# A decoder layer in full precision: the loop over head groups written out, the output weights' low part split over two engines, pass 0's softmax tail moved

## The diff under test

The hardware loop becomes Python code written out for all eight groups, on every engine. The first half of the heads of `wo_low` is written by GpSimd, the other half by VectorE right after `wo_high`, with a semaphore of its own. In pass 0 VectorE does `values_low` before `shift`, and pass 0's `sums` and `normalise_probs` come in pass 1 after its second `times_cos`.

```diff
-        def over_groups(eng, iteration, finish):
-            for c in range(CHUNKS):
-                iteration(c, 0, c, c == 0, False)
-            with eng.Fori(1, G - 1) as g:
+        def over_groups(iteration, finish):
+            for g in range(G):
                 for c in range(CHUNKS):
-                    iteration(g * CHUNKS + c, g, c, False, False)
-            for c in range(CHUNKS):
-                iteration(ALL - CHUNKS + c, G - 1, c, False, True)
+                    iteration(g * CHUNKS + c, g, c, g == 0 and c == 0, g == G - 1)
             finish(ALL)
...
             def load_wqkv(g):
                 sp.wait_ge(wo_low_done, g)
+                sp.wait_ge(wo_low_rest_done, g)
...
-            with sp.Fori(2, G) as g:
+            for g in range(2, G):
                 load_wqkv(g)
                 load_wo(g)
...
                     if c == 0:
                         pe.wait_ge(wo_low_done, g)
+                        pe.wait_ge(wo_low_rest_done, g)
                     if c == 1:
                         pe.wait_ge(wo_low_done, g + 1)
+                        pe.wait_ge(wo_low_rest_done, g + 1)
...
                 v.tensor_copy(wo_high[:, :, :], stage_wo).then_inc(wo_high_done, 1)
 
+                dve.wait_ge(wo_high_done, g + 1)
+                low(wo_low[:, 2:REP, :], stage_wo[:, 2:REP, :], wo_high[:, 2:REP, :].bitcast(F32))\
+                    .then_inc(wo_low_rest_done, 1)
...
                 times_cos(n, c, 1)
                 if last_of_group:
                     split_w_high(g + 1, n, 1)
+                if n == 1:
+                    sums(0)
+                    normalise_probs(0)
...
+                if first:
+                    values_low(n, first)
                 shift(n)
                 if not first:
...
                     mixed_low(m, 2)
-                values_low(n, first)
+                    values_low(n, first)
...
-                sums(n)
-                normalise_probs(n)
+                if not first:
+                    sums(n)
+                    normalise_probs(n)
...
-                gp.tensor_tensor(wo_low[:, :, :], stage_wo, wo_high[:, :, :].bitcast(F32),
+                gp.tensor_tensor(wo_low[:, 0:2, :], stage_wo[:, 0:2, :], wo_high[:, 0:2, :].bitcast(F32),
                                  ALU.subtract).then_inc(wo_low_done, 1)
```

More of the change, by code:

```diff
@@ L169, in decoder_layer @@
         wo_high_done, wo_low_done = sem("wo_high_done"), sem("wo_low_done")
+        wo_low_rest_done = sem("wo_low_rest_done")
         projected = sem("projected")
@@ L390, in attention_a @@
             def attention_a(m):
-                if not isinstance(m, int) or m >= 1:
+                if m >= 1:
                     pe.wait_ge(o_low_done, 4 * m)
@@ L610, in finish @@
                 score_x(0)
-            over_groups(pe, iteration, finish)
+            over_groups(iteration, finish)
             for s in range(1, STEPS):
@@ L653, in swap @@
                 act.wait_ge(projected, PROJ_TILES * n + j + 1)
-                if not isinstance(n, int) or ROPE_TILES * n + j >= 2:
+                if ROPE_TILES * n + j >= 2:
                     act.wait_ge(rotated, ROPE_TILES * n + j - 1)
@@ L678, in mixed_high @@
                 act.wait_ge(mixed, 4 * m + r + 1)
-                if r >= 2 or not isinstance(m, int) or m >= 1:
+                if r >= 2 or m >= 1:
                     act.wait_ge(out_projected, 4 * m + r - 1)
@@ L799, in finish @@
                 mixed_high(m, 3)
-            over_groups(act, iteration, finish)
+            over_groups(iteration, finish)
             for s in range(1, STEPS):
@@ L947, in stats_landed @@
                 dve.wait_ge(norm_step[k], 2 * t + 1)
-                if not isinstance(t, int) or t >= 1:
+                if t >= 1:
                     dve.wait_ge(rstd_done[k], t)
@@ L1070, in iteration @@
                 m, mc = n - 1, (c - 1) % CHUNKS
-                first_group = isinstance(g, int) and g == 0
+                first_group = g == 0
                 last_chunk = last_group and c == CHUNKS - 1
@@ L1142, in finish @@
                 dve.wait_ge(routing_zeroed, 1)
-            over_groups(dve, iteration, finish)
+            over_groups(iteration, finish)
             for s in range(1, STEPS):
@@ L1225, in iteration @@
                     split_wo_low(g)
-                if isinstance(g, int) and g == 0:
+                if g == 0:
                     add_bias(c)
-            over_groups(pool, iteration, lambda n: None)
+            over_groups(iteration, lambda n: None)
             pool.wait_ge(projected, ALL * PROJ_TILES)
```

## The computation

```python
H, G, D = (NUM_Q_HEADS, NUM_KV_GROUPS, HEAD_SIZE)      # 32, 8, 128
q = (x @ Wq).reshape(B, T, H, D).transpose(0, 2, 1, 3)
k = (x @ Wk).reshape(B, T, G, D).transpose(0, 2, 1, 3)
v = (x @ Wv).reshape(B, T, G, D).transpose(0, 2, 1, 3)
q = _apply_rope(q, cos, sin)
k = _apply_rope(k, cos, sin)
scores = jnp.einsum('bgrtd,bgsd->bgrts', qg, k) * D ** (-0.5)
scores = jnp.where(causal, scores, -jnp.inf)
probs = jax.nn.softmax(scores, axis=-1)
out = jnp.einsum('bgrts,bgsd->bgrtd', probs, v)
return out @ Wo + bo
```

## Where the time went without the edit

| what | value |
|---|---|
| median of 3 runs (lowest to highest) | 1306.45 us (1306.27 to 1306.65) |
| the profiled execution's own time, and its span | 1306.59 us, 1304.8 us |
| busy: PE, DVE, POOL, ACT | 1221.5, 836.5, 661.8, 566.3 us |
| instructions executed | 25965 |
| chain that ended last: PE, issue, POOL, DVE | 60%, 16%, 12%, 9% |
| L1189 POOL wo_low, x8 | 36.8 us, 4601 ns each |
| instruction queue of the DMA | 91 packets, 1.49 MB |
| mean granted clock of TensorE | 0.97 |

### One profiled run, no edit

The page is one execution under the profiler, slowest core; times in us unless marked ns, Lnnn a source line. Parts: engine busy times, 40 slices in busy tenths (PEclk is TensorE's granted clock), DMA queues, the critical chain, the costliest instruction groups (busy, mean ns, idle before and its releaser), DMA issues.

```text
span 1304.8 us, 25965 instructions
## 1 busy us (share of the span) xinstructions
PE 1221.5 (94%) x9952; PEld 1018.8 (78%) x9952; DVE 836.5 (64%) x1397; ACT 566.3 (43%) x994; POOL 661.8 (51%) x626
## 2 busy tenths in 40 slices
PE   7799999989998999999998999899999999788875
PEld 6688888878887888878887888688888887666664
DVE  6557665656566655746574657566666558889983
ACT  4444444424443444444443444244444445355552
POOL 5855844344435353635364543444364433367774
PEclk9899999989999999989999999899999999889996
DMA  6100110010000010001000100000000002011110
GB/s 223 51 2 1 37 49 1 1 34 14 36 1 34 1 49 1 8 27 49 1 1 34 49 1 1 34 30 20 1 33 1 1 1 69 26 35 60 51 40 35
DMA packets 12927, 37.26 MB, mean 29 GB/s; under 512 B 2784, under 2 KB 3424, under 8 KB 10896
## 3 DMA queue, kind: packets, MB, share of 16 engines
q1 hardware_dynamic: 12816, 35.61, 7.9%
HBM read 31.41 MB, written 4.19 MB: 27 GB/s over the span
## 4 chain that ended last, share of the span: by engine, by line
PE 60%; issue 16%; POOL 12%; DVE 9%; ACT 2%; DMA 0%; POOLq 0%; SPq 0%; DVEq 0%; ACTq 0%
PE ps L337 10%; PE ps L338 10%; PE ps L339 10%; PE ps L371 7%; PE ps L373 6%; PE ps L372 6%; PE ps L385 4%; POOL swapped L1196 4%; POOL q_rot L1204 3%; POOL wo_low L1189 2%; PE ps L348 1%; PE ps L361 1%; PE ps L362 1%; DVE stats L942 1%; ACT pt L642 1%
## 5 line engine op out<-in xcount | busy, mean ns | idle before, releaser
L1196 POOL TENSOR_TENSOR swapped<-swapped,const 128x512 f32<-128x512 f32 x160 | 206.5, 1291 | 376.4 <-ACT swapped L642 373.3
L642 ACT ACTIVATE swapped<-ps 64x512 f32<-64x512 f32 x320 | 189.8, 593 | 431.4 <-PE ps L339 400.7
L337 PE MATMUL ps<-x_high,w_high 128*128 128x512 f32 x768 | 308.3, 401 | 12.7 <-DVE v_low L832 5.9
L338 PE MATMUL ps<-x_low,w_high 128*128 128x512 f32 x768 | 305.2, 397 | 15.2 <-issue 15.2
L873 DVE TENSOR_TENSOR by_cos<-ps,const 128x512 f32<-128x512 f32 x160 | 110.7, 692 | 305.3 <-ACT swapped L642 255.2
L339 PE MATMUL ps<-x_high,w_low 128*128 128x512 f32 x768 | 305.2, 397 | 0.0
L371 PE MATMUL ps<-wo_high,o_high 128*128 128x512 f32 x512 | 204.0, 398 | 0.9
L373 PE MATMUL ps<-wo_high,o_low 128*128 128x512 f32 x512 | 199.5, 390 | 0.0
L372 PE MATMUL ps<-wo_low,o_high 128*128 128x512 f32 x512 | 199.4, 389 | 0.0
L339 PEld LDWEIGHTS ps<-x_high,w_low 128*128 128x128 f32 x768 | 147.8, 192 | 47.4 <-issue 16.2
L337 PEld LDWEIGHTS ps<-x_high,w_high 128*128 128x128 f32 x768 | 148.1, 193 | 45.5 <-issue 7.5
(11 more groups left out here) (106 smaller groups left out, 1778.5 us busy)
## 6 DMA issues: line engine op xcount, KB each, us to landing
stage<-in_wqkv SPq DMA_DIRECT2D x7, 1536.0 KB, 6.6
stage<-in_wo SPq DMA_DIRECT2D x8, 1024.0 KB, 4.8
ctx_t<-in_ctx SPq DMA_DIRECT2D x16, 256.0 KB, 2.8
out<-final SPq DMA_DIRECT2D x16, 256.0 KB, 2.1
resid<-in_x SPq DMA_DIRECT2D x3, 1024.0 KB, 12.8
stage<-in_wqkv SPq DMA_DIRECT2D x1, 1280.0 KB, 8.7
resid<-in_x SPq DMA_DIRECT2D x4, 256.0 KB, 4.2
raw_w<-in_f_w SPq DMA_DIRECT2D x1, 1024.0 KB
```

Source lines behind the costliest of these rows:

```text
L337: mm(acc, w_high[:, k, cols], x_high[:, k, tok], start=(k == 0), stop=False)
L338: mm(acc, w_high[:, k, cols], x_low[:, k, tok], start=False, stop=False)
L642: return nc.scalar.activation(dst, src, ACT.Copy)
L1196: gp.tensor_tensor(part, part, sin.unsqueeze(1).to_broadcast([P, 8, T]), ALU.mult)\
```

## On the chip

Change in run time: -3.0%.

The changed kernel takes 1267.75 us (median of 4 runs, 1262.77 to 1269.57); the kernel before, run beside it, 1306.51 us. The ratio is 0.9697, 95% interval 0.9667 to 0.9728: 38.8 us less by the medians.

The account below looks back on a forecast made before the run. TensorE was taken to bound the attention stage, so only its waits or lower clock could pay. Loop 34 us, pass 0 4 us and output weights 1 us summed to 39 us, giving 1267 us, range 1259 to 1280.

Parts of the forecast that it names:

- TensorE's five jumps back: Loop over groups: writing it out removes 20.6 us of TensorE idle time and about 13 us of lost clock, 34 us in all.
- 13 us for the lower clock: After the hardware loop's five back edges: estimated 5 x 2.7 us lost to lower clock, from one window showing 2.8 us.
- The stall belongs to the jump back, not to the weights: Boundary into group 7, straight code with a weight load under way: TensorE busy 10.00 of 10 us, so the jump stalls.
- Pass 0: TensorE's 5.9 us wait for v_low at pass 1's start mostly goes; later exponential returns some: 3 to 5 us, 4 taken.
- The output weights' second half: Low part of the output weights: the half added to VectorE fits in its slack.
- Output weights: Low part: halving GpSimd's 4.6 us instruction frees it for next rotations; q_rot waits total 2.5 us; at most 2, 1 taken.
- The way to the other side: Written-out code of five engines, loaded all the time, stalls TensorE when late: about 1312 us; chance of slower 0.02.

## Review

### Why the prediction was right, and which of its terms missed

Forecast was 1267 us (1259 to 1280), as the sum of 34 us from the loop, 4 us from pass 0 and 1 us from the output weights. Measured was 1267.75 us.

**The main cause: TensorE's five jumps back.** The forecast took 20.6 us of TensorE standing with no releaser, in five pairs, for the price of the loop's jumps, and added 13 us for the lower clock after them. The passes that follow a jump took 199.71 us in sum before and take 165.23 us now, 34.5 us less. With the loop alone written out the kernel took 1272.96 us beside 1306.55 us for the kernel before; with the loop put back in the changed kernel it took 1300.14 us. With the loop written out on TensorE alone, 1274.88 us: nearly all of it is one engine's jump. The idle gaps are 20.6 us of the 34.5; the other 13.9 us are mostly matmuls at the lower clock, of which the trace shows 57 starting 0.43 us apart in place of 0.23, thus 11.4 us. Another 1.6 us belong to the ten gaps themselves: close matmuls start 0.23 us apart though one takes 0.39, so a gap costs 0.16 us more than its idle time. The forecast's 13 us for the clock came out well in part by luck: it took 2.7 us for each of the five jumps (13.5 in sum), from one window behind one of them, but the trace has 14, 8, 14, 8 and 13 slow matmuls behind them, which is 2.8 us at most and 1.6 us at least.

**The stall belongs to the jump back, not to the weights.** That was argued from the boundary into the last group, straight code already, where a weight load runs and TensorE is busy 10.00 us of 10. It held as far as whether there is a stall at all: with straight code the load and the code stream go side by side and TensorE doesn't wait. But the load was not innocent of the stall's length. With the loops kept and the load of the output weights merely held back until TensorE had done two tiles of the new group, the longer gap went from 3.0 to 1.6 us and the kernel took 1297.43 us, beside 1306.55. In the trace the second of the two instruction packets of a jump starts only as that load ends, 4.4 to 5.1 us after the first; with the load held back it starts 3.0 to 3.2 us after it. The boundary in straight code could not show this: there an instruction packet runs beside a load too, but TensorE does not stand meanwhile. That it has its code ahead of time there is the likely reason, which no run tests. This step was right in its verdict and too simple in its reason.

The Trainium skill, Advanced Engine Details and Errata, under Control Flow Timing, gives about 51 ns for a branch that is always taken and about 108 ns for a compare and branch. The trace differs for what the kernel pays: the two gaps at one jump are 3.9 to 4.4 us together, and the clock's part comes on top. Here the price of the jump is not the branch but the wait for what comes after it.

**Pass 0: the mechanism was right, and part of its gain was lost elsewhere.** The forecast was that doing the low part of v (v_low) ahead of the shift of the scores removes most of a wait of 5.9 us, and that a late exponential gives some back: 3 to 5 us, 4 taken. Pass 1 became 2.5 us shorter. The wait for v_low fell to 0.5 us. But the shift now follows v_low, the exponential follows the shift, and the first swap on ScalarE stands behind the exponential. The chain of waits of the kernel after:

```profile
38.98 0.68 DVE v_low L832
...
41.69 1.19 DVE row_max L893 x2
...
44.20 1.79 DVE prob L897
...
46.02 0.02 ACT prob L663
...
46.55 0.58 ACT swapped L642
...
47.76 0.70 DVE by_cos L877
...
48.50 0.50 PE ps L335
...
49.55 0.43 PE ps L335
```

TensorE starts pass 1 4.4 us earlier (40.42 in place of 44.79 us), runs two tiles, and then waits 2.3 us for the cosine product of the first. So it still stands once, and still runs at the lower clock after it (8 matmuls in place of 10 in the records). What was saved is 5.3 us of one wait less 2.3 us of a new one, 3.0 us, and that lies within the forecast's 3 to 5. The sums and the normalising, moved under pass 1, lie on no chain here.

**The output weights' second half did not fit in VectorE's slack everywhere.** The forecast gave VectorE the second half of the low part of the output weights at no cost. In the later passes that held; in pass 0, where TensorE waits for VectorE and GpSimd, it did not. The last rotation of pass 0, before:

```profile
33.28 0.69 DVE L873 TENSOR_TENSOR by_cos<-ps,const 128x512 f32<-128x512 f32 x1 [0.31 <-ACT swapped L642]
35.44 1.26 POOL L1204 TENSOR_TENSOR q_rot<-by_cos,swapped 128x512 f32<-128x512 f32 x1
```

and after:

```profile
33.00 2.19 DVE L832 TENSOR_TENSOR wo_low<-stage,wo_high 128x1024 fp32r<-128x1024 f32 x1
34.08 2.25 POOL L1206 TENSOR_TENSOR swapped<-swapped,const 128x512 f32<-128x512 f32 x1
35.12 0.68 DVE L877 TENSOR_TENSOR by_cos<-ps,const 128x512 f32<-128x512 f32 x1
36.40 1.26 POOL L1214 TENSOR_TENSOR q_rot<-by_cos,swapped 128x512 f32<-128x512 f32 x1
```

VectorE's half takes 2.19 us there, the cosine product behind it starts 1.8 us later, GpSimd's step of the rotation takes 2.25 us in place of 1.27, and the rotation is 1.0 us late. TensorE pays for it twice: the turn of the v tile starts 0.34 us later (it now waits 1.1 us for that cosine product; before, 0.8 us for ScalarE's copy), and the wait for q_rot ahead of the scores is 1.3 us in place of 0.7. With the loop put back and the split kept, that wait is 1.3 us as well. These 0.9 us are a price of the split that the forecast put at nothing. They are why passes 0 and 1 together gained only 2.15 us, where the new order by itself was worth about 3.1. No run has the one without the other; this division is read from the traces.

**Output weights: sized too small, and not for the reason given.** The forecast was 1 us, at most 2, from 2.5 us of waits for q_rot. The passes behind the split take 2.4 us less in sum (33.03 to 33.08 us each before in six of seven, 32.68 or 32.69 us now); less the 0.9 us in pass 0 that is 1.5 us. With the loop kept and only the split and pass 0's order changed, these passes took the same 32.7 us, so the split alone is enough for it. Writing out the loop alone took 1.0 us off them, so the two gains overlap and can't be added. The waits that went are six of 0.3 us, 1.8 us; 0.6 us more went that stood in no wait. Taking half of the 2.5 us was the error. GpSimd's half did not take half the time, though. The timeline of the kernel after:

```profile
963.40 1.22 DVE L846 CAST wo_high<-stage 128x2048 fp32r<-128x2048 f32 x1
964.66 1.23 DVE L832 TENSOR_TENSOR wo_low<-stage,wo_high 128x1024 fp32r<-128x1024 f32 x1
964.70 3.44 POOL L1199 TENSOR_TENSOR wo_low<-stage,wo_high 128x1024 fp32r<-128x1024 f32 x1 [16.11 <-DVE wo_high L846]
966.75 0.69 DVE L877 TENSOR_TENSOR by_cos<-ps,const 128x512 f32<-128x512 f32 x1 [0.86 <-ACT swapped L642]
968.10 1.29 POOL L1206 TENSOR_TENSOR swapped<-swapped,const 128x512 f32<-128x512 f32 x1
```

The whole of it took GpSimd 4.61 us before; its half takes 3.44 us when it starts with VectorE's, and took 2.37 us in pass 0, where VectorE had been done. 3.44 less VectorE's 1.23 is 2.21, near the 2.37 of the lone one: the two halves went one after the other rather than side by side. VectorE's 2.19 us in pass 0, in place of 1.23, fell beside a GpSimd operation in the same way. The Trainium skill, SBUF — State Buffer, under SBUF: two separate sides, states that VectorE with two SBUF inputs and GpSimd share one pair of ports that one of them holds for its whole instruction; the trace agrees, with 1.07 us more for GpSimd's half (3.44 less 2.37). The next rotation thus came 1.2 us earlier relative to the high part (968.10 less 963.40 is 4.70 us; before, 1008.24 less 1002.37 is 5.87), not 2.3, and that was enough.

**The way to the other side.** It was that written-out code must be loaded all the time and would stall TensorE. The bytes speak against it: the two instruction queues moved 1.65 MB with the loop and 1.59 MB without. With TensorE's loop alone written out they moved 1.45 MB: the loop had not spared TensorE's code from being loaded, it had cost loading. For the other engines it had spared a little (0.16 MB on their queue with the loops, 0.28 MB without). And no wait of TensorE without a releaser shows in passes 1 to 31 of the kernel after.

**The end.** From pass 31 on nothing is changed, yet this part took 2.1 us longer in the profile (220.70 and 218.56 us). In its last 44 us the granted clock averages 0.62 after and 0.70 before; across the six kernels profiled this part took 218.6 to 221.6 us, and the 221.6 us are of one that kept the loop. It was longer where that clock was lower (0.62 in three of the six, which took 220.7 to 221.6 us), so it seems to go with the clock rather than with the change. Each kernel was profiled once, so how far it scatters within one kernel is not shown.

**How near the sum came.** By the passes, the jumps gave 34.5 us where 34 were forecast, the new order in pass 0 about 3.1 where 4 were, and the split 1.5 net where 1 was: 39.1 us in all, less the 2.1 us of the end. That the time of 1267.75 us lies within 1 us of the forecast is in part luck: the runs of the kernel after lie 6.8 us apart.

### What to carry to other kernels

Read the jumps of a hardware loop in the waits of the engine that bounds the kernel: a wait without a releaser, as many times as the loop jumps, just behind the first instructions of the body. What the clock loses afterwards is to be added to it; here it was two thirds as much as the gaps. If the loop can't be written out for every engine, write it out for that one alone; if not even that, keep large loads away from the jump. Before work is moved to an engine with slack on average, look at each stage where that engine is the late one: here it had none in pass 0. Splitting work between VectorE and GpSimd buys less than half where both read the same memory at the same time; start one of the halves when the other is over, or count the sum.

### What the runs showed of the hardware

One jump back cost TensorE about 6.9 us (34.5 in five), in two gaps with four matmuls between them, while the same jumps on the other engines cost the kernel at most about 2 us altogether by the medians (1274.88 against 1272.96 us), with overlapping ranges. Each jump of TensorE brought two instruction packets of 16 KB. A looped body was no lighter on the instruction queues than straight code: 1.65 MB for 25965 executed instructions, 1.59 MB for 24797. A load of weights that costs TensorE no wait beside straight code held back the second packet behind a jump and lengthened the gap by 1.4 us. And the runs of the kernel after lie further apart (1262.77 to 1269.57 us) than those of the kernel before beside them (1306.27 to 1306.65; in the session of the experiments 1303.81 to 1308.1): the shortest had a mean granted clock of 0.985, the longest 0.977. What sets that is open.
